# The last product of an expert layer, made from high and low parts, with single buffers in the tile loop

**Profiler page.** How to read it: one execution, slowest core, us unless ns; L and a number is a source line. 1 busy time by engine, 2 the same in 40 slices (tenths; PEclk the granted TensorE clock), 3 DMA queues, 4 the chain that set the end, 5 groups by cost and what they waited for, 6 DMA issues and landing times.

```text
span 345.9 us, 6433 instructions
## 1 busy us (share of the span) xinstructions
PE 328.1 (95%) x1495; PEld 235.6 (68%) x1496; DVE 212.3 (61%) x523; ACT 143.2 (41%) x384; POOL 175.7 (51%) x153
## 2 busy tenths in 40 slices
PE   7999999999889998999999999999999999999980
PEld 6454555545445554577888888888888888888860
DVE  5889999999998995778775432432432432432420
ACT  2466775847634237485552232232232232222210
POOL 5888588979998956433322331332332332232231
PEclk9999999999989999999999999999999999999995
DMA  6656868999977324634233313313313313223000
GB/s 179 160 117 207 267 214 239 258 306 328 313 254 240 107 78 124 201 62 74 50 46 65 58 33 58 59 33 60 54 33 60 61 21 60 51 33 59 4 1 0
DMA packets 37897, 40.00 MB, mean 116 GB/s; under 512 B 5360, under 2 KB 32752, under 8 KB 37872
## 3 DMA queue, kind: packets, MB, share of 16 engines
q1 hardware_dynamic: 29712, 30.36, 30.4%
q0 software_dynamic: 7152, 8.43, 14.5%
q10 hardware_dynamic: 1008, 0.92, 0.9%
HBM read 26.14 MB, written 16.56 MB: 123 GB/s over the span
## 4 chain that ended last, share of the span: by engine, by line
PE 79%; DVE 6%; DMA 5%; issue 3%; SPq 2%; ACT 2%; POOL 1%; POOLq 1%; DVEq 0%; ACTq 0%
PE conv_ps L1288 27%; PE conv_ps L1158 19%; PE gate_ps L1335 9%; PE rank_ps L1335 8%; PE mix_ps L1324 4%; DMA xr<-in_x_dram 3%; PE vc_ps L1206 2%; PE mix_ps L1147 2%; PE conv_ps L1266 1%; PE vc_ps L1137 1%; PE mix_ps L1168 1%; PE gate_ps L1184 1%; DVE mixT L812 1%; DMA regions<-filler 1%; PE gate_ps L1176 1%
## 5 line engine op out<-in xcount | busy, mean ns | idle before, releaser
L533 POOL DMA_INDIRECT out_dram<-ys,idx x39 | 60.6, 1555 | 134.8 <-ACT ys L727 100.3
L1158 PE MATMUL conv_ps<-kv,toep 128*128 128x512 f32 x192 | 89.1, 607 | 0.1
L1046 DVE COPY gT<-mix_ps 128x512 f32<-128x512 f32 x34 | 23.5, 691 | 88.6 <-PE mix_ps L1324 88.6
L1288 PE MATMUL conv_ps<-W13h,xTh 128*128 (+1 forms) x140 | 63.9, 456 | 0.0
L480 POOL TENSOR_TENSOR kv<-vcT 128x1024 f32<-128x1024 f32 x30 | 58.5, 1960 | 9.2 <-PE conv_ps L1158 7.8
L1158 PEld LDWEIGHTS conv_ps<-kv,toep 128*128 128x128 f32 x192 | 35.3, 193 | 35.9 <-issue 35.5
L1288 PE MATMUL conv_ps<-W13h,xTl 128*128 (+1 forms) x140 | 55.2, 394 | 0.0
L1288 PE MATMUL conv_ps<-W13l,xTh 128*128 (+1 forms) x140 | 55.0, 393 | 0.0
L806 DVE TENSOR_TENSOR z<-conv_ps,vcT 128x1024 f32<-128x1024 f32 x32 | 39.0, 1219 | 6.2 <-PE conv_ps L1158 6.1
L812 DVE TENSOR_REDUCE mixT<-z 128x128 f32<-128x1024 f32 x32 | 38.8, 1213 | 0.2
L497 POOL DMA_INDIRECT regions<-rows,dest x32 | 31.6, 987 | 13.8 <-issue 6.9
(11 more groups left out here) (185 smaller groups left out, 463.2 us busy)
## 6 DMA issues: line engine op xcount, KB each, us to landing
W<-in_L_ffn_w_dram SPq DMA_DIRECT2D x24, 512.0 KB, 6.2
xin<-regions SPq DMA_DIRECT2D x39, 129.0 KB, 2.5
kpad<-in_L_xattn_k_dram SPq DMA_DIRECT2D x16, 128.0 KB, 4.1
toep<-kpad SPq DMA_DIRECT2D x16, 128.0 KB, 3.6
out_dram<-xn SPq DMA_DIRECT2D x16, 128.0 KB, 5.1
xr<-in_x_dram SPq DMA_DIRECT2D x14, 128.0 KB, 3.3
cr<-in_ctx_dram SPq DMA_DIRECT2D x14, 128.0 KB, 4.2
regions<-filler SPq DMA_DIRECT2D x12, 129.0 KB
```

The source lines that it names most:

```text
L533: pool.indirect_dma_start(out=out_rows, out_offset=bass.IndirectOffsetOnAxis(ap=idx[q4][:, :], axis=0), in_=ys[q][:, :], in_offset=None, b ...
L1046: dve.tensor_copy(gT[:, q].rearrange("p m t -> p (m t)"), g).then_inc(s_gT, 1)
L1158: mm = pe.matmul(conv_ps[m][:, c * 512:(c + 1) * 512], toep[:, h % 3, (m - n) * P:(m - n + 1) * P], kv[:, h % 2, n].rearrange("p b j i -> ...
L1288: mm = pe.matmul(bank, x_part[:, r, m, :], w_part, start=(m == 0 and w_part is high and x_part is xTh), stop=(m == LB - 1 and x_part is xTl))
```

**Timings so far.**

- median of three runs: 346.07 us
- the profiled execution's own time: 347.69 us
- its span in the profile: 345.9 us
- mean granted TensorE clock: 0.985
- TensorE busy: 328.1 us (95%)
- VectorE busy: 212.3 us (61%)
- ScalarE busy: 143.2 us (41%)
- GpSimd busy: 175.7 us (51%)
- TensorE's share of the chain that ended last: 79%

**Task.**

```python
x = x + mix(layernorm(x), k, fside, ctx, ctx)      # x: (16, 128, 256), first half
# second half, x as 2048 rows of 256; E, TOPK, H, I = 8, 2, 256, 512
def ffn(x, w_gate, w1, w3, w2):
    logits = 30 * tanh(x @ w_gate / 30)
    probs = softmax(logits)
    weights = probs * (mask of the two largest)
    for e in range(8):
        h = silu(x @ w1[e]) * (x @ w3[e])           # (rows, 512)
        out = out + h @ w2[e] * weights[:, e:e+1]   # w2[e]: (512, 256)
    return out
x = x + ffn(layernorm(x), ...)
```

**Patch.** The product with w2 in the late tiles is made of three part products, as those with w1 and w3 are. For that W2 gets a high copy (ScalarE) and a low one (GpSimd), expert by expert; the turned gated rows are copied to a high part by ScalarE and their low part is subtracted by VectorE. The buffers xTh, xTl, the gated rows and their turned parts are single now, the gate is written over the SiLU result, and early tiles have buffers of their own in memory that is used again later. Within a step the turn of the gated rows comes first, then both split products of the next tile, then the turn of x, then the result product.

```diff
+        def high_chunk2(act, e):
+            act.activation(W2h[:, e], W2[:, e], ACT.Copy).then_inc(s_high2, 1)
+
+        def low_chunk2(pool, e):
+            pool.wait_ge(s_high2, e + 1)
+            pool.wait_ge(s_y, EARLY)
+            pool.tensor_tensor(W2l[:, e], W2[:, e], W2h[:, e].bitcast(F32), ALU.subtract).then_inc(s_low2, 1)
...
@@ GpSimd
-            steps(pool, add, [0], TILES, 1, 4)
+            def tile(s, q4, live):
+                if isinstance(s, int) and 0 <= s - EARLY + 1 < E:
+                    low_chunk2(pool, s - EARLY + 1)
+                add(s, q4)
+
+            steps(pool, tile, [0], TILES, 1, REST)
...
@@ ScalarE
+            def take_xT(s):
+                act.wait_ge(s_xTps, s + 1)
+                act.wait_ge(s_h3, s)
+                after(act, s_xTl, s - EARLY)
+                act.activation(xTh[:, :, :].rearrange("p m t -> p (m t)"), xT_bank[:, 0:L], ACT.Copy).then_inc(s_xT, 1)
...
             def gate(n, r):
                 act.wait_ge(s_h1, n + 1)
-                after(act, s_gated, n - 1)
...
+                act.wait_ge(s_gTps, n)
+                act.activation(act1[:, :], h1_bank[r], ACT.Silu).then_inc(s_act, 1)
+
+            def take_gT(n):
+                act.wait_ge(s_gTps, n + 1)
+                act.wait_ge(s_y, n)
+                act.activation(gTh[:, :, :].rearrange("p m t -> p (m t)"), gT_bank[:, :], ACT.Copy).then_inc(s_gT, 1)
...
             take_xT2(PAIRS - 2)
+            act.wait_ge(s_conv, H * LB)
+            high_chunk2(act, 0)
+            high_chunk2(act, 1)
             soften(PAIRS - 2)
...
             def tile(s, q4, live):
...
+                e = s - 2 if isinstance(s, int) and s - 2 < E else None
+                if isinstance(s, int) and s == TILES + 1:
+                    take_gT_last(s - 2)
+                elif now_y:
+                    take_gT(s - 2)
+                if e is not None:
+                    high_chunk(act, e, 0)
                 if now_h:
                     gate(s - 1, 1 - q)
+                if e is not None:
+                    high_chunk(act, e, 1)
+                if now_x:
+                    take_xT(s)
+                if isinstance(s, int) and s - 3 < E:
+                    high_chunk2(act, s - 3)
                 if now_y:
                     weigh_y(s - 2, (q4 - 2) % 4)
...
@@ VectorE
             def gate(n, r):
                 dve.wait_ge(s_act, n + 1)
                 dve.wait_ge(s_h3, n + 1)
...
+                dve.tensor_tensor(act1[:, :], act1[:, :], h3_bank[r], ALU.mult).then_inc(s_gated, 1)
...
+            def low_gT(n):
+                dve.wait_ge(s_gT, n + 1)
+                dve.wait_ge(s_y, n)
+                dve.tensor_tensor(gTl[:, :, :].rearrange("p m t -> p (m t)"), gT_bank[:, :],
+                                  gTh[:, :, :].bitcast(F32).rearrange("p m t -> p (m t)"),
+                                  ALU.subtract).then_inc(s_gTl, 1)
...
             def tile(s, q4, live):
...
+                e = s - 3 if isinstance(s, int) and s - 3 < E else None
+                if isinstance(s, int) and s == TILES + 1:
+                    low_gT_last(s - 2)
+                elif now_y:
+                    low_gT(s - 2)
+                if isinstance(s, int) and s - 4 < E:
+                    low_chunk(dve, s - 4, 1)
                 if isinstance(s, int) and s == TILES:
                     gate_last(s - 1, 1 - q)
...
+                elif now_h:
+                    gate(s - 1, 1 - q)
                 if now_meta:
+                    low_x(s)
                     meta(s, q4)
...
+                if e is not None:
+                    low_chunk(dve, e, 0)
...
@@ TensorE
+            def times_w2(n, q, parts=1):
+                e = expert_of(n)
+                each = KB // parts
+                after(pe, s_ys, EARLY if isinstance(n, int) and n == EARLY else n - 1)
+                if isinstance(n, int) and n < REST:
+                    pe.wait_ge(s_low2, e + 1)
+                y = y_bank[q][:, 0:L]
+                for a in range(parts):
+                    pe.wait_ge(s_gT, n + 1 + a)
+                    for W in (W2h, W2l):
+                        for m in range(a * each, (a + 1) * each):
+                            pe.matmul(y, gTh[:, m, :], W[:, bass.ds(e, 1), m, :], start=(m == 0 and W is W2h), stop=False)
+                for a in range(parts):
+                    pe.wait_ge(s_gTl, n - EARLY + 1 + a)
+                    for m in range(a * each, (a + 1) * each):
+                        mm = pe.matmul(y, gTl[:, m, :], W2h[:, bass.ds(e, 1), m, :], start=False, stop=(m == KB - 1))
                 mm.then_inc(s_y, 1)
...
             def tile(s, q4, live):
                 q = q4 % 2
                 now_x, now_h, now_y = live
...
+                if isinstance(s, int) and s == TILES + 1:
+                    last_turns(s - 2)
+                    times_w2(s - 2, q, 2)
+                    return
+                if now_y:
+                    transpose_g(s - 2)
+                if now_h:
+                    late_h1(s - 1, 1 - q)
                 if isinstance(s, int) and s == TILES:
...
                 if now_h:
-                    late_h1(s - 1, 1 - q)
+                    late_h3(s - 1, 1 - q)
                 if now_x:
                     transpose_x(s, q)
-                if now_y:
-                    transpose_g(s - 2, q)
-                if now_h:
-                    late_h3(s - 1, 1 - q)
                 if now_y:
                     times_w2(s - 2, q)
```

More of the change, by code:

```diff
@@ L85, in xattn_ffn_kernel @@
[L85 to L99, removed]
@@ L128, in xattn_ffn_kernel @@
[L128 to L140, removed]
@@ L148, in xattn_ffn_kernel @@
         xin = sb("xin", [P, 2, ROW])
[L149 to L153, removed]
+        xTh = sb("xTh", [P, LB, P], F32R)
+        xTl = sb("xTl", [P, LB, P], F32R)
+        act1 = sb("act1", [P, INNER])
+        gTh = sb("gTh", [P, KB, P], F32R)
+        gTl = sb("gTl", [P, KB, P], F32R)
         ys = [sb(f"ys{q}", [P, L]) for q in range(2)]
@@ L159, in xattn_ffn_kernel @@
         with ExitStack() as plain, ExitStack() as mixing:
+            W2 = sb("W2", [P, E, KB, L], scope=plain)
             W13 = sb("W13", [P, E, 2, LB, INNER], scope=plain)
@@ new lines, in xattn_ffn_kernel @@
+            region_i = sb("region_i", [P, E], I32, scope=mixing)
+            region = sb("region", [P, E], scope=mixing)
+            expert_i = sb("expert_i", [P, E], I32, scope=mixing)
+            pid_i = sb("pid_i", [P, 1], I32, scope=mixing)
+            pid_b = sb("pid_b", [P, 1], I32, scope=mixing)
+            pid_f = sb("pid_f", [P, 1], scope=mixing)
+            pid_bf = sb("pid_bf", [P, 1], scope=mixing)
+            head_i = sb("head_i", [P, H], I32, scope=mixing)
+            head_f = sb("head_f", [P, H], scope=mixing)
@@ new lines, in xattn_ffn_kernel @@
+            row0 = sb("row0", [P, 1], scope=mixing)
+            out_row = sb("out_row", [P, H], scope=mixing)
+            neg_half = sb("neg_half", [P, 4], scope=mixing)
+            wg = sb("wg", [P, LB, E], scope=mixing)
+            sum1 = sb("sum1", [P, 4, 1], scope=mixing)
+            nm1 = sb("nm1", [P, 4, 1], scope=mixing)
+            st1 = sb("st1", [P, FIRST, 6], scope=mixing)
+            mv1 = sb("mv1", [P, FIRST, 2], scope=mixing)
+            ssq1 = sb("ssq1", [P, 4, 1], scope=mixing)
@@ new lines, in xattn_ffn_kernel @@
+            ve = sb("ve", [P, 2, 4], scope=mixing)
+            rstd = sb("rstd", [P, 2, 4], scope=mixing)
+            nmr1 = sb("nmr1", [P, 2, 1], scope=mixing)
+            st2 = sb("st2", [P, 2, 6], scope=mixing)
+            mv2 = sb("mv2", [P, 4, 2], scope=mixing)
+            nm2 = sb("nm2", [P, 2], scope=mixing)
+            nmr2 = sb("nmr2", [P, 2, 1], scope=mixing)
+            th = sb("th", [P, 2, E], scope=mixing)
+            ex = sb("ex", [P, 2, E], scope=mixing)
+            esum = sb("esum", [P, 2], scope=mixing)
@@ new lines, in xattn_ffn_kernel @@
+            rsum = sb("rsum", [P, 2], scope=mixing)
+            best = sb("best", [P, 2, 8], scope=mixing)
+            best_at = sb("best_at", [P, 2, 8], U32, scope=mixing)
+            hot = sb("hot", [P, 2, TOPK, 3, E], BF16, scope=mixing)
+            hpos = sb("hpos", [P, 2, TOPK, E], scope=mixing)
+            next_at = sb("next_at", [P, 2, E], scope=mixing)
+            dest = sb("dest", [P, SLOTS, TOPK], I32, scope=mixing)
+            earlier = sb("earlier", [P, P], BF16, scope=mixing)
@@ new lines, in xattn_ffn_kernel @@
+            ones16 = sb("ones16", [P, P], BF16, scope=mixing)
+            rows = sb("rows", [P, SLOTS, TOPK, ROW], scope=mixing)
+            xn = sb("xn", [P, 4, L], scope=mixing)
+            tile_i = sb("tile_i", [1, LATER], I32, scope=mixing)
+            tile_f = sb("tile_f", [1, LATER], scope=mixing)
+            tile_after = sb("tile_after", [1, LATER], scope=mixing)
+            one_row = sb("one_row", [1, E], scope=mixing)
```

(211 more changed lines are left out.)

116 lines of the change are left out of this document (32 added, 84 removed).

**Forecast.** TensorE was taken to set the pace from about 190 us, the output adds before that. About 29 tiles gain 0.22 us, 6.4 in all, less up to 1 us: 346.1 - 5.5 gives 340.6 us, range 336.5 to 346.

**Effect.** The edit cost 1.9% of the run time.

The changed kernel takes 353.44 us (median of four runs, 350.92 to 355.59) against 346.22 us for the kernel before (median of four): ratio 1.0194, 95% interval 1.0141 to 1.0247. It is slower, by 1.4 to 2.5%. The profiled execution is the slowest of the four: 355.59 us with a span of 353.6 us and a mean granted TensorE clock of 0.971; the other three runs had spans of 352.5, 350.4 and 349.0 us at 0.971, 0.979 and 0.995. Even the last of them, 350.92 us at nearly the full clock, is longer than every run of the kernel before (347.72 at most).

A forecast was written before the change was run, and what follows sets the result against it.

The forecast's parts named there:

- W2's own split: Late tiles, off TensorE's path: one more 1.05 us ScalarE chunk per tile for eight tiles, ScalarE nearly as full as TensorE.
- a longer tail and stalls at the hand-over to the late tiles: Longer low-part chain in the tail and some stalls where late tiles begin: take back up to 1 us.
- The product itself: Result product on TensorE: twelve one-pass products of 256 columns take 1.4 to 1.5 us, replacing eight records in 1.73.
- The rival: Result product: weight load not hidden behind 256 columns, 0.16 us each, twelve take 1.92 us, kernel 353 us; slower had 0.14.
- The gain per tile: TensorE's pace from about 190 us: about 29 tiles gain 5.15 - 4.93 = 0.22 us each, 6.4 us in all.
- Single buffers and the new order: Late tiles: x's copy and subtraction fall under the result product and turns, so single buffers should stall little; no size.
- The limit by the adds: Output adds, one after another, up to 190 us: 4.87 us each, no gain there; afterwards no tile goes much below that.

**Why the prediction was wrong.**

The prediction said 340.6 us with a range of 336.5 to 346 and a chance of 0.8 for faster; the changed kernel took 353.44 us against 346.22.

**The main cause.** W2's low part is subtracted on GpSimd, eight times 128x1024 with both inputs in on-chip memory, in the same tiles in which VectorE subtracts the low parts of W1 and W3, also from two inputs in on-chip memory. VectorE's subtraction stands until GpSimd's is through: its sixteen chunks took 39.2 us instead of 18.8, single ones up to 4.76 instead of 1.22. Behind them in VectorE's queue wait the gate and with it TensorE. Between the first and the thirteenth of the 39 adds to the output the kernel so lost 13.3 us in the profiled run. With nothing but that subtraction moved to VectorE the kernel took 341.83 us, a ratio of 0.9869 to the kernel before; with nothing but eight GpSimd subtractions of this size added to the kernel before, that one took 356.24 us, a ratio of 1.0238 (on this chip the kernel before takes 347.38 us).

**The step that failed.** The prediction listed "W2's own split" among the work off TensorE's path, priced it as one 1.05 us chunk of ScalarE per tile, and allowed up to 1 us for a longer tail and stalls at the hand-over to the late tiles together. GpSimd's half of the split had no price at all: this term, put at nothing without a reason, is what failed. By the ratios to the kernel before, 1.0194 with it on GpSimd and 0.9869 with it on VectorE, it was worth about 11 us. By its idle time, 3.15 to 3.55 us between two adds in the kernel before, it would have seemed free, since one subtraction takes 2.95 us. What counted here was what the instruction did to VectorE while it ran. The Trainium skill says it on the page "SBUF — State Buffer", section "Who interferes with whom": "A DVE instruction with two SBUF inputs contends with a GpSimd instruction that reads SBUF, not with one that only writes it" (DVE is VectorE, SBUF the on-chip memory). The runs agree on each half: GpSimd's reads stretched VectorE's two-input chunks from 1.22 to 2.46 us on average, while 27.0 us of GpSimd fills in the same places left them at 1.22 us, and a VectorE subtraction with one input in PSUM, where TensorE's results go, took its usual 0.69 us during a GpSimd subtraction.

**What the stalls set off.** The prediction had no term for the clock. After TensorE had been busy for only 1.90 of 5 us (165 to 170 us) its granted clock was 0.50 in the next 5 us, the level of 1.2 GHz, and twelve products took 4.53 us instead of 2.81. This came three times (4.53, 4.35 and 4.28 us), 4.7 us in all, so 4.7 of the 13.3 us are the lower clock in these products and not the wait itself. It also fits the spread of the runs: 353.6 us of span at a mean clock of 0.971, 349.0 at 0.995. How much of that spread is clock alone no experiment separated. The clock isn't the main cause: the run at 0.995 took 350.92 us, still 4.7 us more than the median before. With the subtraction on VectorE, and the waits gone, the clock stayed at 1.00 from 160 to 220 us.

**The product itself was priced right.** The prediction took 1.4 to 1.5 us for the twelve products, from half of a 512-column split product plus 0.01 us. They took 1.42 us, 0.119 us each, against 1.73. The rival, that the weight load does not hide behind only 256 columns and each product takes 0.16 us, did not come true, so the kernel ended slower for another reason than the one named. The 0.16 us came from no row: a weight load is recorded at 0.19 us, and the products still start 0.119 us apart.

**The gain per tile was oversized.** Forecast were 5.15 - 4.93 = 0.22 us for 29 tiles, 6.4 us. Measured from the thirteenth to the last add, 26 steps went from 132.5 to 128.3 us: 4.2 us, 0.16 each. That 128.3/26 is 4.93 is chance, as the stretch has the loop's shorter end in it. From the thirteenth to the twenty-ninth add the changed kernel needs 5.01 us for a tile (80.2 us for 16) and the kernel before 5.17 (82.7 us). TensorE's pieces would allow 4.88: what is missing sits in the twelve products with w1 and w3, which took 2.81 us at 321.80 us but 2.85 to 3.01 us for most of the loop, where the kernel before kept 1.39 us for six. At 221.52 us the weight load for the first of them waits 0.17 us with no semaphore to blame. It is the same with the subtraction on VectorE (5.02 us for a tile). Its cause no run shows. The loss of 13.3 us covered the 4.2 us three times over.

**Single buffers and the new order** were forecast to stall little, and that was right: with them and the plain product, without any split of W2 or of the gated rows, the kernel took 348.27 us against 347.38, a ratio of 1.0011 with an interval of 0.9984 to 1.0038.

**The limit by the adds** was forecast to hold the stage of the first late tiles at 4.87 us per tile, as before. With the subtraction on VectorE it did, nearly: the first nine steps took 43.5 us, 4.84 each, against 43.8. That no later tile can go much below 4.87 us is not so: where GpSimd's fills had delayed the adds, they caught up at 4.71 us each (208.79 to 246.50 us, eight steps), the shortest 4.44.

**What the sum was worth without the clash.** With the subtraction on VectorE the kernel gained 347.38 - 341.83 = 5.5 us, the very number forecast. Some luck is in it: the last 26 steps gained 0.16 us each instead of 0.22, but the three before them 1.0 us together, so that the 29 steps from the tenth to the last add went from 147.8 to 142.6 us, 5.2 less, against a forecast of 6.4 less up to 1.

**What to carry to other kernels.**

Before work is moved to an idle GpSimd, list what VectorE runs at that time. Here, where VectorE had two inputs in on-chip memory and GpSimd read there too, VectorE's instruction ended 1.09 us after GpSimd's, and whatever stood behind it in VectorE's queue paid for it. Three ways out were seen to work in these runs: one of VectorE's two inputs in PSUM (0.69 us, not held); a GpSimd that only writes (1.22 us, not held); or both pieces on VectorE. The eight subtractions cost VectorE 9.8 us when it made them itself, and the kernel ended 1.3% faster than before; made by GpSimd they cost VectorE 20.4 us. An instruction several times as long as the same instruction elsewhere, with "issue" in the chain and no semaphore to blame, is the sign to look at the other engine's timeline.

**What the runs showed of the hardware that was not expected.**

A 128x1024 fp32 subtraction took 1.22 us on VectorE and 2.91 to 2.97 us on GpSimd (one record of eight 3.41) with two different inputs and an fp32r output, but 2.46 us on GpSimd with the same tensor as both inputs and a plain fp32 output; which of the two differences makes it shorter no run separates. In one pair VectorE's record starts 0.72 us ahead of GpSimd's (180.58 and 181.30 us) and still ends 1.09 us after it; GpSimd's recorded start overlaps its own add before (180.27 to 181.83 us), so which instruction really came first stays open. VectorE is not always the one that is held: its subtraction recorded at 156.31 us kept its 1.22 us while GpSimd's, recorded from 156.38 us on, is the one of 3.41 us.
